# Eight graphs per core through four residual blocks: three small VectorE operations written in another form or on another engine

### What does this kernel compute?

```python
x = _layernorm(x + _L0_gnn_ref(x, adj, adj, ..., 128), axis=-1)   # 8-head attention, scores * 2 adj
x = _layernorm(x + _L1_gnn_ref(x, adj, L1_gnn_w, L1_gnn_a), axis=-1)
x = _layernorm(x + _L2_gnn_ref(x, adj, ...), axis=-1)
x = _layernorm(x + _L3_gnn_ref(x, adj, ...), axis=-1)             # hypergraph convolution
```

```python
H = (adj != 0).astype(x.dtype)
Dn = jnp.where(Dn > 0, 1.0 / Dn, 0.0)
Be = jnp.where(Be > 0, 1.0 / Be, 0.0)
m = Be[:, :, None] * jnp.einsum('nce,nch->neh', H, xw)
out = Dn[:, :, None] * jnp.einsum('nce,neh->nch', H, m)
```

### What was edited?

It has four edits.

1. The four products HTB of each quad (L970) are written with a second operation (add 0.0) and an accumulator output that nobody reads, in a new row of `deg`.
2. The two clamps of counts (L965, L982) get the same form.
3. `qbias` leaves DVE. ACT does it, as a copy with scale, between `x0_high@0` and `qk@0`.
4. For the last norm of graphs 6 and 7, DVE adds eps right behind the aggregation, and POOL does the power alone.

```diff
@@ ORDER @@
-        "bv x0_high@0 qk@0 wv_high v_bias exp0@0 x0_high@2 x0_high@4 exp1@0 wo_high w1l_high exp1@1 bW exp0@1 probsT0@0 qk@2 probsT1@0",
+        "bv x0_high@0 qbias qk@0 wv_high v_bias exp0@0 x0_high@2 x0_high@4 exp1@0 wo_high w1l_high exp1@1 bW exp0@1 probsT0@0 qk@2 probsT1@0",
...
-        "wq wk qbias bv_low mask0@0 mask1@0 v@0 rsum0@0 mask0@1 rsum1@0 mask1@1 HT0 wa rsum1@1 w2c rsum0@1 v@2 mask0@2 sumadj",
+        "wq wk bv_low mask0@0 mask1@0 v@0 rsum0@0 mask0@1 rsum1@0 mask1@1 HT0 wa rsum1@1 w2c rsum0@1 v@2 mask0@2 sumadj",
@@ rstd_of, POOL @@
-                nc.gpsimd.tensor_tensor(vareps[n][:, r:r + 1], mv[n][:, r, 1:2], eps[:, :], ALU.add).then_inc(signal("gpsimd_step"), 1)
-                pool.wait_ge(signal("gpsimd_step"), next_step("gpsimd_step"))
+                if n != "4" or g < ON_DVE:
+                    nc.gpsimd.tensor_tensor(vareps[n][:, r:r + 1], mv[n][:, r, 1:2], eps[:, :], ALU.add).then_inc(signal("gpsimd_step"), 1)
+                    pool.wait_ge(signal("gpsimd_step"), next_step("gpsimd_step"))
@@ scalar @@
+            def qbias(_):
+                act.wait_ge(signal("loaded_cols"), 16)
+                nc.scalar.activation(q_bias[:, :], col("bq", KD), ACT.Copy, scale=2.0 * SCALE).then_inc(signal("q_bias"), 1)
@@ vector @@
-            def qbias(_):
-                dve.wait_ge(signal("loaded_cols"), 16)
-                nc.vector.tensor_scalar(q_bias[:, :], col("bq", KD), 2.0 * SCALE, None, ALU.mult).then_inc(signal("q_bias"), 1)
@@ HT_quad @@
-                nc.vector.tensor_scalar(deg[:, 1, own], deg[:, 0, own], 1.0, None, ALU.max).then_inc(signal("vector_step"), 1)
+                nc.vector.tensor_scalar(deg[:, 1, own], deg[:, 0, own], 1.0, 0.0, ALU.max, ALU.add, accum_out=deg[:, 8, quad:quad + 1]).then_inc(signal("vector_step"), 1)
...
-                    nc.vector.tensor_scalar(HTB[:, g % 4], HT[:, g % 4], deg[:, 2, g:g + 1], None, ALU.mult).then_inc(signal("HTB"), 1)
+                    nc.vector.tensor_scalar(HTB[:, g % 4], HT[:, g % 4], deg[:, 2, g:g + 1], 0.0, ALU.mult, ALU.add, accum_out=deg[:, 7, g:g + 1]).then_inc(signal("HTB"), 1)
@@ Dinv_quad @@
-                nc.vector.tensor_scalar(deg[:, 3, own], deg[:, 6, own], TINY, None, ALU.max).then_inc(signal("vector_step"), 1)
+                nc.vector.tensor_scalar(deg[:, 3, own], deg[:, 6, own], TINY, 0.0, ALU.max, ALU.add, accum_out=deg[:, 8, 2 + quad:3 + quad]).then_inc(signal("vector_step"), 1)
@@ norm_stats @@
-                nc.vector.bn_aggr(mv[n][:, r, :], stats[n][:, r, :]).then_inc(signal("mean_var" + n), 1)
+                aggregate = nc.vector.bn_aggr(mv[n][:, r, :], stats[n][:, r, :])
+                if n == "4" and g >= ON_DVE:
+                    aggregate.then_inc(signal("vector_step"), 1)
+                    dve.wait_ge(signal("vector_step"), next_step("vector_step"))
+                    dve.wait_ge(signal("rstd4"), g - 1)
+                    nc.vector.tensor_scalar(vareps[n][:, r:r + 1], mv[n][:, r, 1:2], EPS, None, ALU.add).then_inc(signal("mean_var4"), 1)
+                else:
+                    aggregate.then_inc(signal("mean_var" + n), 1)
```

More of the change, by code:

```diff
@@ L160, in pipeline_program @@
         HTB = sb("HTB", [128, 4, N])
-        deg = sb("deg", [128, 7, GRAPHS])
+        deg = sb("deg", [128, 9, GRAPHS])
         dinv = sb("dinv", [128, 4, N])
@@ L895, in _ @@
                       "w1_high": w1_high, "w2_high": w2_high, "bv": bv_parts, "b": b_parts, "wa": wa, "gram": gram_copy, "bias2": bias2, "bW": bW,
-                      "Dinv0": lambda g: Dinv(0), "Dinv1": lambda g: Dinv(1), "qk": qk, "v_bias": v_bias_copy, "v2_bias": v2_bias_copy, "u": u_copy,
+                      "Dinv0": lambda g: Dinv(0), "Dinv1": lambda g: Dinv(1), "qk": qk, "qbias": qbias, "v_bias": v_bias_copy, "v2_bias": v2_bias_copy, "u": u_copy,
                       "exp0": lambda g: exp_half(g, 0), "exp1": lambda g: exp_half(g, 1),
@@ L1207, in x4_norm @@
                 norm_apply("4", g, x4[:, g % 2], x4[:, g % 2]).then_inc(signal("normed4_dve"), 1)
-            stages = {"x4": x4_norm, "wq": lambda _: wqk_parts(0), "wk": lambda _: wqk_parts(1), "qbias": qbias, "wa": wa, "bias2_low": bias2_low, "bv_low": bv_low, "b_low": b_low, "w2c": w2_centred,
+            stages = {"x4": x4_norm, "wq": lambda _: wqk_parts(0), "wk": lambda _: wqk_parts(1), "wa": wa, "bias2_low": bias2_low, "bv_low": bv_low, "b_low": b_low, "w2c": w2_centred,
                       "sumadj": sumadj, "HT0": lambda g: HT_quad(0), "HT1": lambda g: HT_quad(1), "Dinv0": lambda g: Dinv_quad(0),
```

### Where does the old version spend its time?

One profiled execution on the slowest core, in us unless ns is written; L12 is line 12 of the kernel. 1 busy time (PEld: TensorE's weight loads), 2 busy tenths in 40 slices (PEclk: granted clock), 3 DMA queues, 4 the chain that ended last, 5 costly groups with the idle time before them and its releaser, 6 DMA issues.

```text
span 146.2 us, 3851 instructions; the slowest of 8 cores (144.4 to 146.2 us)
## 1 busy us (share of the span) xinstructions
PE 132.9 (91%) x1120; PEld 118.9 (81%) x1120; DVE 120.1 (82%) x500; ACT 89.7 (61%) x291; POOL 84.0 (57%) x150
## 2 busy tenths in 40 slices
PE   7697899999998799998999999999999999999850
PEld 7685889788996779886978989889988999988730
DVE  0084599399899999999999999999989899885881
ACT  4216999979997586685966894745533552644400
POOL 4033392892726579749569666724816457846261
PEclk9999998899999999999999999999999999999997
DMA  5799999500000000000000000000001001110002
GB/s 74 203 270 309 307 318 330 168 6 4 0 4 2 0 4 0 2 4 4 0 0 0 4 2 0 0 7 0 0 2 40 0 0 36 43 38 27 9 36 72
DMA packets 4472, 8.51 MB, mean 58 GB/s; under 512 B 610, under 2 KB 2274, under 8 KB 4452
## 3 DMA queue, kind: packets, MB, share of 16 engines
q1 hardware_dynamic: 4452, 8.28, 18.8%
HBM read 7.23 MB, written 1.05 MB: 57 GB/s over the span
## 4 chain that ended last, share of the span: by engine, by line
issue 26%; POOL 25%; PE 21%; DVE 16%; DMA 4%; ACT 4%; POOLq 1%; SPq 1%; DVEq 0%; ACTq 0%
PE ps L415 9%; POOL rstd L360 7%; DMA wqk_raw<-wqk_dram 4%; POOL vareps L356 3%; POOL x3b L388 3%; POOL probs L347 3%; PE ps L665 2%; PE ps L471 2%; DVE x L979 2%; DVE probs L1023 2%; POOL w_s L300 2%; POOL x L340 2%; DVE stats L1001 2%; POOL rstdh L360 1%; PE ps L486 1%
## 5 line engine op out<-in xcount | busy, mean ns | idle before, releaser
L808 ACT ACTIVATE probs<-probs,neg_max 128x128 f32<-128x128 f32 x64 | 24.9, 394 | 5.2 <-DVE neg_max L1028 5.2
L347 POOL TENSOR_TENSOR probs<-probs,rsum 128x512 f32<-128x512 f32 x16 | 17.6, 1105 | 12.1 <-DVE rsum L1035 12.0
L360 POOL TENSOR_TENSOR rstd<-vareps,minus_half 128x1 f32<-128x1 f32 x32 | 18.6, 582 | 2.5
L356 POOL TENSOR_TENSOR vareps<-mv,eps 128x1 f32<-128x1 f32 x32 | 6.3, 196 | 20.7 <-DVE mv L1007 20.5
L1023 DVE CUSTOM_DVE_ANT_0 probs<-ps,adj_s 128x128 f32<-128x128 f32 x64 | 14.6, 284 | 4.1 <-PE ps L471 4.1
L1001 DVE BATCH_NORM_STATS2 stats<-x 128x6 f32<-128x256 f32 x32 | 13.4, 419 | 0.3
L415 PE MATMUL ps<-w_s,hs 128*128 128x256 f32 x96 | 13.3, 290 | 0.0
L415 PE MATMUL ps<-w_s,mxs 128*128 128x512 f32 x48 | 12.4, 394 | 0.0
L808 ACT ACTIVATION_READ_ACCUMULATOR probs<-probs,neg_max 128x1 f32 x64 | 12.4, 193 | 0.0
L415 PEld LDWEIGHTS ps<-w_s,hs 128*128 128x128 f32 x96 | 12.0, 189 | 0.2
L1012 DVE TENSOR_SCALAR x<-x,mv,rstd 128x256 f32<-128x256 f32 x26 | 10.2, 402 | 1.5 <-POOL rstd L360 1.4
(11 more groups left out here) (159 smaller groups left out, 379.3 us busy)
## 6 DMA issues: line engine op xcount, KB each, us to landing
x0T<-xT_dram SPq DMA_DIRECT2D x4, 256.0 KB, 6.9
w_raw<-w_dram SPq DMA_DIRECT2D x2, 512.0 KB, 9.8
out_dram<-x SPq DMA_DIRECT2D x8, 128.0 KB, 1.9
x<-x_dram SPq DMA_DIRECT2D x1, 768.0 KB, 16.2
wvo_raw<-wvo_dram SPq DMA_DIRECT2D x2, 256.0 KB, 6.7
adjT_s<-adjT_dram SPq DMA_DIRECT2D x1, 512.0 KB, 9.0
wqk_raw<-wqk_dram SPq DMA_DIRECT2D x1, 512.0 KB, 12.4
wqk_raw<-adj_dram SPq DMA_DIRECT2D x1, 512.0 KB, 17.0
```

The lines of the kernel that those rows point to most:

```text
L347: nc.gpsimd.tensor_tensor(probs[:, r, s], probs[:, r, s], rsum[:, r, s].to_broadcast([128, 4, N]), ALU.mult).then_inc(signal(f"probs{half} ...
L356: nc.gpsimd.tensor_tensor(vareps[n][:, r:r + 1], mv[n][:, r, 1:2], eps[:, :], ALU.add).then_inc(signal("gpsimd_step"), 1)
L360: power = nc.gpsimd.tensor_tensor(rstd[n][:, r:r + 1], vareps[n][:, r:r + 1], minus_half[:, :], ALU.pow)
L808: last = nc.scalar.activation(probs[:, r, slot, :], probs[:, r, slot, :], ACT.Exp, bias=neg_max[:, r, slot:slot + 1], accum_out=row_sum[:, ...
```

### How fast was the old version?

| | |
|---|---|
| device time, median of 3 runs | 147.68 us (147.49 to 148.24) |
| the profiled execution's own time | 148.0 us |
| span of its slowest core (core 4) | 146.2 us (the eight: 144.4 to 146.2) |
| PE busy | 132.9 us, 91% of the span |
| DVE busy | 120.1 us, 82% |
| ACT busy | 89.7 us, 61% |
| POOL busy | 84.0 us, 57% |
| DMA | 8.51 MB, nearly all of it in the first 29 us |

### What was expected?

The prediction took TensorE to bound the kernel from 68 us on, behind a late start. Its terms, -1.00 - 0.71 + 0.16 + 0.04 = -1.51 us from the 147.68 median, gave 146.2 us, range 145.5 to 147.2.

### Did it help?

Change in run time: -1.2%.

The changed kernel is faster: 146.11 us median (145.77 to 146.34, 6 executions) against 147.68 for the kernel before on the same chip (147.49 to 148.51, 5 executions); ratio 0.9884, 95% interval 0.985 to 0.9919. By the ratio that is 1.16%, or 1.7 us; the medians lie 1.57 us apart. The sum of the prediction was 1.5.

What follows compares the result with a forecast made beforehand.

Steps and rivals of the forecast that it cites:

- q_bias on ScalarE: Start: q no longer waits behind VectorE's queue, k is copied at 11.00 instead of 12.00; gain 1.00 us.
- the rival in which the start is held: Start: the slowest core may wait for a load instead, so no start gain; 147.2 us, no change, chance 0.09.
- HTB of quad 1: Middle: unstretched HTBs save VectorE 1.24 us, of which TensorE gets back its idle 0.71 us; gain 0.71.
- It is the bound: From 68 us on: TensorE, busy 9.95 of 10 us, bounds the kernel and should keep what it gains.
- The block: Four HTBs of quad 1 on VectorE: 0.96 us in place of 2.20, including one accumulator read of 0.08.
- HTB of quad 0: First quad's HTBs: 1.40 us becomes 0.96, hidden by VectorE's 1.48 us idle before v@2; gain nothing.
- The clamps: Clamps of counts on VectorE: four accumulator reads of 0.084 us, two of them on the path; cost 0.16 us.
- eps: Last norm: graph 7 gains 0.17 us, but graph 6's addition pushes it back 0.21; cost 0.04 us.
- that rival: Tail: VectorE's eps addition is stretched by POOL's power; 146.7 us, still faster, counted within the forecast's chance of 0.60.
- Only the start counts: Middle: VectorE's time at quad 1's HTBs is given back; 146.9 us, just faster, chance 0.15.
- Both in full: Start gains 1.3 us and the middle 1.1 of its 1.24; 145.4 us, chance 0.07.
- The much longer stretch at a lower clock: TensorE, fed earlier, has its 8 us at 0.84 clock grow to three times the length; 148.8 us, slower, chance 0.04.

Runs made afterwards that it cites:

- forms: Changed kernel with each quad's HTBs accumulating or plain, scalar by pointer or number 0.5; undisturbed 218 to 346 ns, cores at 0.82 of full clock, no ratio given.
- clamps_alone: Kernel before with only the four clamps of counts in the accumulating form; ratio 0.9964 (0.992 to 1.0008).
- htb_alone: Kernel before with only the accumulating HTBs; ratio 0.9896 (0.9837 to 0.9954).
- eps_alone: Kernel before with only VectorE adding eps for graphs 6 and 7 of the last norm; ratio 0.9985 (0.9937 to 1.0033).
- qbias_alone: Kernel before with only q's bias moved to ScalarE; ratio 0.9925 (0.9878 to 0.9971).

### Why was the prediction right, and where it was wrong?

The forecast was 146.2 us in a range of 145.5 to 147.2, and 146.11 came. Its two gains, the start and the HTBs of quad 1, are the two that came. That the number came so close is in part luck: four of its terms were mis-sized, a collision took away part of the middle's gain, and two pauses of VectorE that the prediction had not seen are gone, which gave back about as much.

**q_bias on ScalarE, 1.00 predicted.** The mechanism held line by line: k copied 0.03 behind TensorE's end, ScalarE's q no longer behind q_bias, 4.54 us for the 4.6 expected. For the kernel's time it was worth 0.89, since core 7 became the slowest by a weight that came late. That was the rival in which the start is held, and on this core it took 0.1 of the gain rather than all. On cores 1 and 2 a load took more: bW waited 0.42 and 0.56 us for w_raw, and from scores@0 to the first HTB of quad 1 they took 53.20 and 52.89 us in place of 52.3.

**HTB of quad 1, 0.71 predicted, 1.1 to 1.3 measured.** The step that failed is "it gets back its idle 0.71 us", with what follows it, "The rest becomes a lead of DVE over a busy PE, worth nothing". The 0.71 is counted from a modelled end: four transposes (L678) have 0.65 us, but sT follows their start by 0.49 in the changed kernel (65.62 to 66.11), so TensorE really lost 0.71 + 0.16 = 0.87. Some 5 us behind the HTBs TensorE (its products at L685, on core 2) and VectorE (ahead of `leaky`) both led by 0.96, and not by 0.71. The collision then cut it to 0.41, and it stood at 0.57 to 0.71 some 38 us later. That this is the predicted 0.71 or a little less is luck, as nothing in the prediction had the collision in it. The rest of L's fall, some 0.55, is the two pauses. The sign that was named, 76.8 us from the first HTB to the last norm, missed by as much: 76.28 to 76.44.

**"It is the bound", of TensorE.** A TensorE that is busy for 9.95 of 10 us looked like proof, but it has waits that don't show as idle time, and three transposes more cost nothing at full clock. What bounds there is not shown, since the collision swallowed the added work of either engine. Where TensorE has the lower clock, the claim was true.

**The block, 0.96 predicted, 1.07 measured.** I compared L963 (accumulating, a number) with L970 (plain, a pointer) and read no difference. The two prices, some 0.065 us each for the pointer and for the accumulating form, cancel in just that pair. For the second of them the Trainium skill, VectorE: DVE Perf Modes, section "The perf-mode tier table", gives a plain fp32 tensor_scalar two elements a cycle. The estimate of 0.07 us more per HTB that the prediction worked out from it agrees with forms: 280 against 218 ns, and 346 against 282.

**What was not foreseen** is the stretch of `leaky`. The lead that the edit made moved VectorE by 1 us against POOL, and a pair of operations that had missed each other met; 0.55 us went. The Trainium skill, SBUF — State Buffer, section "Who interferes with whom", says that a plain tensor_scalar can take both of VectorE's interfaces to SBUF, one of which it shares with GpSimd, and that one then blocks for the whole of the other's instruction; and that a VectorE operation with two inputs in SBUF contends with a GpSimd operation that reads SBUF. The runs agree: 0.84 us for `leaky`, 1.02 and 0.76 for plain HTBs, 0.95 for a norm in clamps_alone, each ending 0.08 to 0.14 us behind POOL's operation, and 281 ns (forms) and 344 ns (changed kernel) for accumulating ones beside the same neighbours. The two pauses of VectorE were not foreseen either.

**HTB of quad 0, 0 predicted.** Cores 0 and 3 of the changed kernel take 52.31 us from scores@0 to the first HTB of quad 1, and core 0 of the kernel before 52.32; htb_alone has 52.29 to 52.39 on seven cores. Right. The changed kernel's other cores take longer for other reasons: cores 1 and 2 wait for w_raw, and cores 4 to 7 (53.14 to 53.32) have a granted clock of 0.81 from 22 to 30 us.

**The clamps, 0.16 predicted, 0 measured.** The read is hidden in the wait for the clamp's result. I counted reads of the earlier trace rows without looking at what the next operation waits for.

**eps, 0.04 predicted, 0.15 measured.** Both parts were in the working: graph 7 pushed back (0.21 said, 0.22 measured) and the shorter path for graph 7 (0.17 said, 0.07 measured). The second was too large. The power does start 0.16 sooner: 0.45 us behind the aggregation (139.43 to 139.88), where it was 0.61 in the earlier trace rows. But it takes 0.65 us where it took 0.55, so that 0.07 is left at the norm. The addition itself was not stretched (0.15 us), so that rival fell.

**The other rivals.** "Only the start counts" fell with htb_alone. "Both in full" has the middle's number, but by another mechanism, and the start too high. The much longer stretch at a lower clock did not come: the cores' mean granted clocks are 0.976 to 0.998, as before (0.978 to 0.999). A little of it did: on core 4 the granted clock from 22 to 30 us fell from 0.84 to 0.81, and scores@0 to the first HTB of quad 1 grew from 53.07 to 53.32 us.

**Left open.** L was 74.22 to 74.34 in the kernel before and eps_alone, and 74.00 to 74.17 in qbias_alone and clamps_alone. That is the second pause, 64 us behind the HTBs: the first two have it and the other two don't, on every core. In clamps_alone the first pause is gone as well, but there a norm that met POOL's subtraction (0.95 us in place of 0.41) had cost about as much before. So an edit anywhere in VectorE's stream moved L by 0.2 us or more without touching what L measures. Why the pauses stand where they do is open, and so is what bounds at full clock behind the HTBs.

### What carries over to other kernels?

Before costing the idle time of a pipelined engine, compare start to start with a stretch where it does not wait; the idle time shown is short by the overlap. Ask of a full engine whether extra work on it costs anything, since 99% busy proved nothing here, and then look whether the extra work even arrives: here a collision behind it swallowed both additions. When one engine's stream moves by a microsecond against POOL's, every plain tensor_scalar and every operation with two SBUF inputs within a few microseconds has a new neighbour: look at which collisions go and which come, not only at the one that the edit removes. Before crediting a whole stretch to an edit, follow the lead along the stream and see at which operations it changes; half of it may come from somewhere else. And compare two forms only where they differ in nothing else, down to a number or a pointer as the scalar.

### What did the runs show of the hardware?

- A scalar read by pointer costs a 128x128 tensor_scalar 64 to 66 ns more than a number: 346 against 280 ns accumulating, 282 against 218 plain (forms, core 6).
- The accumulator read of a small operation costs nothing where the next one waits for its result (0.20 us from clamp to reciprocal in both forms).
- A plain HTB is stretched to the end of POOL's 128x512 or 128x256 operation, and not visibly by POOL's 128x1 power.
- An operation with two inputs in SBUF is stretched in the same way: `leaky` from 0.29 to 0.84 us, w2T to 0.83. An accumulating tensor_scalar beside the same POOL operations was not (341 to 348 ns).
- VectorE's stream has pauses of 0.25 to 0.41 us for which the profile names no cause. They stand at the same instruction on all eight cores and at either clock, and move or vanish when the instructions ahead of them on VectorE change.
- At a granted clock of 0.82, 0.41 us more on VectorE cost nothing and three more transposes cost 0.38 us; at full clock the same transposes cost nothing.
